# Queries and keys in chunks of 128 columns, diagonals on ScalarE, a second turn on TensorE, and a new order

### What is the reference?

```python
x = x + tanh(g_xattn[0]) * autocorrelation(layernorm(x), ctx, ctx)   # FFTs of 64, 8 largest lags
x = x + tanh(g_ffn[0])   * routed_low_rank(layernorm(x), A, B, Wq, keys)   # 64 experts of rank 8, 16 largest
x = x + tanh(g_xattn[1]) * cross_attention(layernorm(x), ctx)        # 16 heads of 96, 4 key heads
x = x + tanh(g_ffn[1])   * ffn(layernorm(x))                         # 512 -> 1792 -> 512, fp8

def cross_attention(latents, context):
    hidden = concatenate([context, latents], axis=1)
    q, k, v = latents @ Wq.T, hidden @ Wk.T, hidden @ Wv.T     # heads of 96
    return (softmax(q @ k.T / sqrt(96)) @ v) @ Wo.T

def quant_dequant(x):                                           # per row and chunk of 128
    scale = max(amax(abs(chunk)), 0.0001) / 448
    return fp8_e4m3(chunk / scale) * scale

def ffn(X):
    D = gelu(quant_dequant(X) @ quant_dequant(W0).T + bias0)
    return quant_dequant(D) @ quant_dequant(W1).T + bias1
```

### Which lines change?

Wq and Wk are laid out anew on the host: for each group of four heads, three chunks of 128 columns, each one whole head and a third of the fourth. A group's queries are then 3 x 4 matmuls of 128 columns instead of 4 x 4 of 96, and so are the keys; ScalarE copies the three whole heads in one copy and the fourth from three pieces of 32 partitions. The magic number becomes -24: VectorE subtracts the power once (f32 to bf16), and instead of its second operation on the weights TensorE adds u_power times the diagonal into the same bank. The activations keep both VectorE operations, with their signs swapped. The diagonals of the feed-forward activations move from GpSimd, one operation for up to four chunks, to ScalarE, one activation a chunk, and the largest values that they read become float32. The lists of all engines and the order of the transfers are new; of the lists, the transfers, GpSimd's and VectorE's around the second feed-forward tile are shown. TensorE's and ScalarE's lists are rearranged in the same way, from the start of the kernel to its end.

```diff
@@ -28,7 +28,7 @@
 LN_EPS = 1e-5
 GONE = -1e30
 LOWEST_EXPONENT = 2.0 ** -6
-ROUNDER = 24.0
+ROUNDER = -24.0
 
 
 def transform_tables():
...
@@ -329,7 +329,7 @@
             def powers(dve, u):
                 dve.wait_ge(prep_scaled, 2 * u + 2)
                 if u >= 2:
-                    dve.wait_ge(prep_round, u - 1)
+                    dve.wait_ge(prep_T, 2 * (u - 2) + 2)
                 upper = u_x[:, u % XRING, :, :].bitcast(U16).rearrange("p k (c h) -> p k c h", h=2)[:, :, :, 1]
                 mine = u_power[:, u % 2, :, :]
                 dve.tensor_scalar(mine.bitcast(U16), upper, 0x7F80, None, ALU.bitwise_and).then_inc(prep_power, 1)
@@ -340,23 +340,20 @@
                 dve.wait_ge(prep_power, 2 * u + 2)
                 if u >= 2:
                     dve.wait_ge(prep_T, 2 * (u - 2) + 2)
-                dve.tensor_tensor(u_q[:, u % 2, :, :], u_x[:, u % XRING, :, :], u_power[:, u % 2, :, :], ALU.add)\
+                dve.tensor_tensor(u_q[:, u % 2, :, :], u_x[:, u % XRING, :, :], u_power[:, u % 2, :, :],
+                                  ALU.subtract)\
                    .then_inc(prep_add, 1)
 
-            def rounded(dve, u):
-                dve.wait_ge(prep_add, u + 1)
-                dve.tensor_tensor(u_q[:, u % 2, :, :], u_q[:, u % 2, :, :], u_power[:, u % 2, :, :], ALU.subtract)\
-                   .then_inc(prep_round, 1)
-
             def turn(pe, u, half):
-                pe.wait_ge(prep_round, u + 1)
+                pe.wait_ge(prep_add, u + 1)
                 pe.wait_ge(prep_diag, 2 * u + half + 1)
                 if 2 * u + half:
                     pe.wait_ge(prep_T_sb, 2 * u + half)
                 for k in range(KD):
                     c = half * KD + k
-                    last = pe.matmul(bank[7][:, k * P:(k + 1) * P], u_q[:, u % 2, c, :], u_diag[:, u % 2, c, :],
-                                     start=True, stop=True)
+                    to = bank[7][:, k * P:(k + 1) * P]
+                    pe.matmul(to, u_q[:, u % 2, c, :], u_diag[:, u % 2, c, :], start=True, stop=False)
+                    last = pe.matmul(to, u_power[:, u % 2, c, :], u_diag[:, u % 2, c, :], start=False, stop=True)
                 last.then_inc(prep_T, 1)
 
             def turned(act, u, half):
...
@@ -664,10 +661,10 @@
 
         class attn_pe:
             def keys(pe, to, tokens):
-                for g in range(KV):
-                    at = Q + g * HD
+                for m in range(GROUP - 1):
+                    at = Q + m * P
                     for c in range(KD):
-                        last = pe.matmul(to[0:HD, g * P:(g + 1) * P], wqkv[:, c, at:at + HD], tokens(c),
+                        last = pe.matmul(to[:, m * P:(m + 1) * P], wqkv[:, c, at:at + P], tokens(c),
                                          start=(c == 0), stop=(c == KD - 1))
                 return last
 
...
@@ -718,12 +715,11 @@
                         pe.wait_ge(attn_q_sb, n - 1)
                     elif t == 0:
                         pe.wait_ge(updated["mix"], T)
-                for h in heads:
-                    at = (g * GROUP + h) * HD
-                    for c in range(KD):
-                        last = pe.matmul(bank[n % 2][0:HD, h * P:(h + 1) * P], wqkv[:, c, at:at + HD], a_nT[:, c, :],
-                                         start=(c == 0), stop=(c == KD - 1))
-                if heads[-1] == GROUP - 1:
+                at = (g * (GROUP - 1) + m) * P
+                for c in range(KD):
+                    last = pe.matmul(bank[n % 2][:, m * P:(m + 1) * P], wqkv[:, c, at:at + P], a_nT[:, c, :],
+                                     start=(c == 0), stop=(c == KD - 1))
+                if m == GROUP - 2:
                     last.then_inc(attn_q, 1)
 
             def score(pe, t, g):
...
@@ -781,10 +777,16 @@
                     last.then_inc(attn_o, 1)
 
         class attn_act:
+            def keys(act, source, to):
+                source = by_head(source[:, 0:(GROUP - 1) * P])
+                act.copy(to[:, 0:GROUP - 1, :, :], source[0:HD, :, :, :])
+                for m in range(GROUP - 1):
+                    last = act.copy(to[m * THIRD:(m + 1) * THIRD, GROUP - 1, :, :], source[HD:P, m, :, :])
+                return last
+
             def keys_context(act, t):
                 act.wait_ge(attn_kc, t + 1)
-                act.copy(a_k[:, t, :, 1:3, :], bank[6][0:HD, :].rearrange("p (g b s) -> p g b s", b=2, s=SEQ))\
-                   .then_inc(attn_kc_sb, 1)
+                attn_act.keys(act, bank[6], a_k[:, t, :, 1:3, :]).then_inc(attn_kc_sb, 1)
 
             def values_context(act, t):
                 act.wait_ge(attn_vc, t + 1)
...
@@ -812,8 +813,12 @@
                 act.wait_ge(attn_q, n + 1)
                 if n >= 2:
                     act.wait_ge(attn_s, n - 1)
-                act.copy(a_q[:, n % 2, :, :, :].rearrange("p b h q -> p h b q"), by_head(bank[n % 2][0:HD, :]))\
-                   .then_inc(attn_q_sb, 1)
+                source = by_head(bank[n % 2][:, 0:(GROUP - 1) * P])
+                to = a_q[:, n % 2, :, :, :].rearrange("p b h q -> p h b q")
+                act.copy(to[:, 0:GROUP - 1, :, :], source[0:HD, :, :, :])
+                for m in range(GROUP - 1):
+                    last = act.copy(to[m * THIRD:(m + 1) * THIRD, GROUP - 1, :, :], source[HD:P, m, :, :])
+                last.then_inc(attn_q_sb, 1)
 
             def exp(act, t, g):
                 n = t * KV + g
@@ -956,6 +961,23 @@
                     act.wait_ge(ffn_up, t * NG)
                 act.copy(f_xT[:, :, :], bank[5][:, :].rearrange("p (k c) -> p k c", c=P)).then_inc(ffn_xT_sb, 1)
 
+            def diagonal_x(act, t):
+                act.wait_ge(ffn_x, t * FX + 2)
+                if t:
+                    act.wait_ge(ffn_xT, t)
+                for c in range(KD):
+                    last = act.activation(f_xdiag[:, c, :], ident16[:, :], ACT.Copy, scale=f_xlargest[:, c:c + 1])
+                last.then_inc(ffn_xdiag, 1)
+
+            def diagonal(act, t, g):
+                n = t * NG + g
+                act.wait_ge(ffn_d, n * FD + 2)
+                if t:
+                    act.wait_ge(ffn_dT, n - NG + 1)
+                for c in range(*GROUPS[g]):
+                    last = act.activation(f_diag[:, c, :], ident16[:, :], ACT.Copy, scale=f_largest[:, c:c + 1])
+                last.then_inc(ffn_diag, 1)
+
             def gelu(act, t, g):
                 n = t * NG + g
                 a, b = GROUPS[g]
@@ -1023,9 +1045,9 @@
                 if t:
                     dve.wait_ge(ffn_xT, t)
                 done(6)
-                dve.tensor_tensor(f_xq[:, :, :], f_x[:, :, :], f_xpower[:, :, :], ALU.add).then_inc(ffn_x, 1)
+                dve.tensor_tensor(f_xq[:, :, :], f_x[:, :, :], f_xpower[:, :, :], ALU.subtract).then_inc(ffn_x, 1)
                 done(7)
-                dve.tensor_tensor(f_xq[:, :, :], f_xq[:, :, :], f_xpower[:, :, :], ALU.subtract).then_inc(ffn_x, 1)
+                dve.tensor_tensor(f_xq[:, :, :], f_xq[:, :, :], f_xpower[:, :, :], ALU.add).then_inc(ffn_x, 1)
 
             def hidden(dve, t, g):
                 n = t * NG + g
...
@@ -1061,31 +1083,14 @@
                 if t:
                     dve.wait_ge(ffn_dT, n - NG + 1)
                 done(2)
-                dve.tensor_tensor(f_q[:, a:b, :], f_s[:, a:b, :], mine, ALU.add).then_inc(ffn_r, 1)
+                dve.tensor_tensor(f_q[:, a:b, :], f_s[:, a:b, :], mine, ALU.subtract).then_inc(ffn_r, 1)
                 done(3)
-                dve.tensor_tensor(f_q[:, a:b, :], f_q[:, a:b, :], mine, ALU.subtract).then_inc(ffn_r, 1)
+                dve.tensor_tensor(f_q[:, a:b, :], f_q[:, a:b, :], mine, ALU.add).then_inc(ffn_r, 1)
 
             def update(dve, t):
                 dve.wait_ge(ffn_e, t + 1)
                 dve.scalar_tensor_tensor(out=xs[:, t, :], in0=f_e, scalar=gates[:, 3:4],
                                          in1=xs[:, t, :], op0=ALU.mult, op1=ALU.add).then_inc(updated["ffn"], 1)
...
@@ -1162,35 +1167,35 @@
         @block.sync
         def _(sp):
             load.tokens(sp, 0)
+            load.raw(sp, 0)
             load.router_keys(sp)
             load.table(sp, "of_context", "of_context", context_table_loaded)
             load.rows_of_context(sp, 0)
+            load.gate_values(sp)
+            load.table(sp, "of_tokens", "of_tokens", tokens_table_loaded)
             load.tokens(sp, 1)
-            load.table(sp, "of_tokens", "of_tokens", tokens_table_loaded)
-            load.raw(sp, 0)
             load.unit_matrix(sp)
             load.rows_of_context(sp, 1)
             load.table(sp, "lags", "from128_swapped", tables_loaded)
             load.raw(sp, 1)
+            load.w_kv(sp)
             load.context(sp)
-            load.w_kv(sp)
-            load.gate_values(sp)
-            load.experts_b(sp)
             load.raw(sp, 2)
-            load.w_q(sp)
             load.raw(sp, 3)
             load.experts_a(sp)
```

(186 more changed lines are left out.)

264 lines of the change are left out of this document (117 added, 147 removed).

### Where does the old version spend its time?

The page is one execution under the profiler, slowest core; times in us unless marked ns, Lnnn a source line. Parts: engine busy times, 40 slices in busy tenths (PEclk is TensorE's granted clock), DMA queues, the critical chain, the costliest instruction groups (busy, mean ns, idle before and its releaser), DMA issues.

```text
span 194.4 us, 3044 instructions; the slowest of 8 cores (191.2 to 194.4 us)
## 1 busy us (share of the span) xinstructions
PE 168.3 (87%) x986; PEld 118.7 (61%) x986; DVE 160.8 (83%) x337; ACT 118.3 (61%) x342; POOL 51.2 (26%) x65
## 2 busy tenths in 40 slices
PE   1896999989899999998999999999989981295992
PEld 1452694555544599978997868678556441163661
DVE  1379969999999989978959699575999998979981
ACT  2145714704616586995797986885779946246561
POOL 1204000423203376222226222004426046206100
PEclk9999579999999999999999999999999998569699
DMA  5998899720010128980011110000000000000002
GB/s 111 220 316 272 303 311 296 273 62 0 5 54 0 54 54 231 268 311 7 2 19 40 55 47 10 0 0 0 2 5 0 0 0 0 0 0 0 3 0 108
DMA packets 7635, 16.72 MB, mean 86 GB/s; under 512 B 818, under 2 KB 1203, under 8 KB 7620
## 3 DMA queue, kind: packets, MB, share of 16 engines
q1 hardware_dynamic: 7620, 16.53, 27.9%
HBM read 16.00 MB, written 0.52 MB: 85 GB/s over the span
## 4 chain that ended last, share of the span: by engine, by line
PE 43%; DVE 31%; DMA 9%; issue 7%; ACT 5%; SPq 2%; POOL 1%; DVEq 0%; ACTq 0%; POOLq 0%
DMA u_raw<-in_W 9%; PE bank L724 7%; PE bank L779 5%; PE bank L670 5%; PE bank L949 4%; PE bank L580 4%; PE bank L676 3%; DVE wprod L521 3%; PE bank L742 2%; PE bank L919 2%; PE bank L765 2%; PE bank L564 2%; DVE u_q L343 2%; DVE f_q L1064 2%; ACT u_x L325 2%
## 5 line engine op out<-in xcount | busy, mean ns | idle before, releaser
L317 POOL TENSOR_TENSOR u_diag<-ident,u_largest 128x512 bf16<-128x512 bf16 x28 | 33.0, 1184 | 84.9 <-PE bank L358 59.7
L325 ACT ACTIVATE u_x<-u_raw,u_inv 128x128 f32<-128x128 bf16 x112 | 34.9, 395 | 3.0 <-DVE u_inv L308 2.6
L724 PE MATMUL bank<-a_nT,wqkv 128*96 128x128 f32 x256 | 30.1, 273 | 0.5 <-ACT a_nT L798 0.5
L724 PEld LDWEIGHTS bank<-a_nT,wqkv 128*96 128x96 f32 x256 | 28.6, 163 | 1.2 <-ACT a_nT L798 0.6
L779 PE MATMUL bank<-wo,a_o 128*128 128x512 f32 x48 | 22.3, 593 | 0.0
L367 ACT CAST w<-bank 128x512 fp32r<-128x512 f32 x28 | 16.3, 581 | 8.3 <-PE bank L358 8.2
L293 DVE TENSOR_REDUCE u_abs<-u_raw 128x8 bf16<-128x1024 bf16 x14 | 17.0, 1211 | 3.7 <-DMA u_raw<-in_W 3.7
L343 DVE TENSOR_TENSOR u_q<-u_x,u_power 128x1024 bf16<-128x1024 f32 x14 | 18.7, 1341 | 0.1
L358 PE MATMUL bank<-u_diag,u_q 128*128 128x128 bf16 x112 | 11.3, 226 | 3.6 <-ACT w L367 1.8
L335 DVE TENSOR_SCALAR u_power<-u_x 128x1024 uint16<-128x1024 uint16 x14 | 10.6, 756 | 4.4 <-ACT u_x L325 4.4
L358 PEld LDWEIGHTS bank<-u_diag,u_q 128*128 128x128 bf16 x112 | 8.5, 101 | 8.3 <-issue 5.9
(11 more groups left out here) (147 smaller groups left out, 343.5 us busy)
## 6 DMA issues: line engine op xcount, KB each, us to landing
u_raw<-in_W SPq DMA_DIRECT2D x14, 256.0 KB, 3.5
wqkv<-in_Wqkv SPq DMA_DIRECT2D x1, 3072.0 KB, 22.2
wo<-in_Wo SPq DMA_DIRECT2D x1, 3072.0 KB, 15.3
wqkv<-in_Wqkv SPq DMA_DIRECT2D x1, 1536.0 KB, 13.4
low_b<-in_B SPq DMA_DIRECT2D x1, 1024.0 KB, 15.4
low_a<-in_A SPq DMA_DIRECT2D x1, 1024.0 KB, 16.3
a_ctx<-in_ctxT SPq DMA_DIRECT2D x1, 768.0 KB, 9.0
xs<-in_x SPq DMA_DIRECT2D x2, 256.0 KB, 4.0
```

The costliest lines, as they stand in the source:

```text
L317: pool.tensor_tensor(u_diag[:, u % 2, part, :], ident16[:, :].unsqueeze(1).broadcast_to([P, KD, P]), spread(u_largest[:, u, part]), ALU.mu ...
L325: last = act.activation(u_x[:, u % XRING, c, :], u_raw[:, u % RING, c, :], ACT.Copy, scale=u_inv[:, u, c:c + 1])
L724: last = pe.matmul(bank[n % 2][0:HD, h * P:(h + 1) * P], wqkv[:, c, at:at + HD], a_nT[:, c, :], start=(c == 0), stop=(c == KD - 1))
```

### How long did it take before?

| what | value |
|---|---|
| time, median of 3 runs | 198.3 us (196.02 to 198.79) |
| the profiled execution | 196.23 us |
| its span, slowest core | 194.4 us (191.2 to 194.4 over the cores) |
| PE busy | 168.3 us (87%) |
| PEld busy | 118.7 us (61%) |
| DVE busy | 160.8 us (83%) |
| ACT busy | 118.3 us (61%) |
| POOL busy | 51.2 us (26%) |
| chain that ended last | PE 43%, DVE 31%, DMA 9%, issue 7%, ACT 5% |

### Faster or slower?

The kernel now needs 5.9% less time.

The kernel after took 185.69 us (median of 4 runs, 184.92 to 186.45) where the kernel before took 198.55 us beside it: a ratio of 0.9406, 95% interval 0.927 to 0.955. The predicted time was 190.5 us, inside its range of 185 to 196.5, but the gain of 12.9 us is well above the forecast 7.8. The profiled execution took 185.09 us, 11.1 us less than that of before. In some executions, whatever the kernel, the cores of one die are slower than the others and the time is some per cent longer; times here are medians of all executions, while ratios and intervals leave such ones out.

A forecast was written before the change was run, and what follows sets the result against it. The prediction took TensorE to bound the attention and VectorE the stage behind it. From 198.3 us it took 5, 3 and 2 us off and added 2.5 for ScalarE's copies and waits: about 190.5 us, range 185 to 196.5.

The forecast's parts named there:

- work off TensorE in the attention: In the attention: fewer passes for queries and keys, against 3.5 us of added turns, net about 5 us less.
- The price of a pass: TensorE's query and key passes: 109 ns each, hardly depending on whether the weights have 96 or 128 columns.
- The price of the second turns: TensorE's turns of the weights: 112 more at about 0.06 us each cost 6.5 us, some 3.5 in the attention.
- Behind the attention: After the attention: 3 us gained from VectorE's dropped operations, about 2 us there, and from diagonals leaving GpSimd.
- In front: Before the attention: 2 us gained, with a few of VectorE's 14 dropped operations in the crowded first 75 us.
- ScalarE's extra copies and new waits: Mostly in the attention: 12 copies each gain three of 254 ns, 7 to 8 us; with waits, 2 to 3 us lost.
- GpSimd's lateness: Diagonals that GpSimd delivered late held TensorE for 3.6 us; the change moves them to ScalarE.

### Why was the prediction right, and the step that failed?

The forecast was 190.5 us from 198.3; measured were 185.7 from 198.6.

- **Main cause: work off TensorE in the attention, in an order that keeps TensorE busy.** The attention took 95.8 us on one core before and 90.6 after, 5.2 us less; the forecast said about 5. Putting the heads of 96 back into the kernel after, alone, raised the time from a ratio of 0.941 (to the kernel before) to 0.992, to 195.8 us. That is about 10 us, the price of the 96 passes of 109 ns (a float32 matmul is two passes) that three chunks of 128 columns save against four heads of 96. The order is the other half of the cause. These are TensorE's times in the attention on the same core, windows rounded to whole us:

| kernel | attention | TensorE busy | idle |
|---|---|---|---|
| before | 96 us | 93.6 us | 2.4 us |
| new order alone | 99 us | 95.6 us | 3.4 us |
| chunks of 128 alone, old order | 94 us | 86.6 us | 7.4 us |
| three parts, old order | 107 us | 94.8 us | 12.2 us |
| after, but heads of 96 | 98 us | 97.3 us | 0.7 us |
| after | 90 us | 89.0 us | 1.0 us |

Where TensorE is hardly idle, its work is the time of the stage; in the old order the work taken off it mostly came back as idle time. Which of the moved calls does this wasn't tested.
- **The price of a pass was right.** 128 columns cost 112 ns where 96 cost 109. By the Trainium skill, TensorE: Matmul & The Clock Gate, LDWEIGHTS (loading the stationary operand), the load's time grows with its columns; the loads' means do (163 ns for 96, 192 for 128), but the pace of the passes here hardly does.
- **The price of the second turns was right.** The second turn adds each unit's powers by a matmul of its own in place of a VectorE operation. 6.5 us forecast, 6.2 measured (eight matmuls in 0.62 us, four in 0.40). With VectorE's operation put back alone the kernel took 189.4 us, a ratio of 0.968, so the trade pays, though not on every core: at like clocks a core was some 1.7 us quicker without the second turns, but without them more cores ran at a low clock.
- **Behind the attention** the forecast counted 3 us, for work off VectorE and for diagonals that GpSimd delivered late; 3.5 were gained. With the diagonals alone back on GpSimd the median span of a core was 2.9 us longer, partly because there they also stop VectorE (last section). A second thing was not counted: TensorE's granted clock (1.00 at its upper level, 0.50 at its lower). From the attention's end to about the last update it was 0.64 to 0.79 over the cores before and 0.82 to 0.89 after. With the new order alone it was 0.68 to 0.79, as before, and with only the heads of 96 put back 0.81 to 0.89, so the rise goes with the second turns and the moved diagonals, not with the order or the chunks. How the 3.5 us divide between these isn't shown.
- **In front** 2 us were forecast, 1.7 gained.
- **The step that failed: ScalarE's extra copies and new waits "should eat 2 to 3 us".** They ate nothing: ScalarE rose from 118.3 to 136.8 us busy, 24.2 of 25 us in the attention, and TensorE still stood at 25.0 of 25, idle for 1.0 us of the attention where it had been idle for 2.4. Without this term the forecast's sum is 188.3 us. The price was real; in the new lists nothing waits for it. With the chunks alone in the old lists, TensorE did 9.7 us less work on one core (166.8 to 157.1 us busy), that core gained 2.9 us, and the kernel's time did not move (ratio 1.003, 0.995 to 1.010). Part of TensorE's new idle time ended with ScalarE's copies there (1.9 of 4.5 us of waits in 50 us), the rest with VectorE.
- **The forecast took the new lists for a source of waits and the parts for the gain. Neither stands alone.** The new lists without the parts took 200.3 us (ratio 1.017), the parts in the old lists 212.5 us (1.077), both together 0.941. That the attention's 5.2 us meet the forecast's 5 is in part luck: the new order alone made it 3.1 us longer, the parts took 8.3 off. One reason why the parts fail in the old lists is shown: with the second turn on TensorE, VectorE may write the powers of a unit only after the unit two before is turned, and waited 16.8 us for it in the old lists, 1.1 us in the new. With a third buffer there, and three calls moved back to their old places, the time fell by about 4 of the 15 us lost. The rest of the loss was not taken apart. The chunks alone lose nothing there, so it comes with the second turns and the diagonals on ScalarE, and some may come from where these were put in ScalarE's old list.
- **What is left of the 12.9 us.** The stages of one core sum to 10.4 us, the profiled executions differ by 11.1, the medians by 12.9. The interval of the ratio, 0.927 to 0.955, spans 9 to 14.6 us, so these don't contradict each other. The profiled execution of before, 196.23 us, was 2 us below its median.

### What carries over to other kernels?

Where an engine is full, work taken off it is time only if the engines that feed it can keep up at the new pace: nearly the same work off TensorE was worth nothing in the kernel's time in the old order (9.7 us off it, 2.9 us gained on the core that was traced), and about 10 us in an order made for it. So price a part in the order it will run in, and before judging an order by itself, or a part by itself, measure all four corners. When a step moves from one engine to another, look for buffers that now live longer (here u_power), since a new reader turns into a new wait of the writer and of everything behind it in the writer's list.

### What did the runs show of the hardware?

A VectorE operation on four elements a partition took 0.89 us beside a GpSimd operation. These are VectorE's and GpSimd's instructions of the kernel before, in order of time (start us, us):

```profile
149.86 1.04 POOL L1087 TENSOR_TENSOR f_diag<-ident,f_largest 128x512 bf16<-128x512 bf16 x1 [0.89 <-DVE f_largest L1043]
...
150.02 0.89 DVE L1047 TENSOR_TENSOR f_inv<-f_inv,to_fp 128x4 f32<-128x4 f32 x1
```

It ends when GpSimd's does, at 150.91 and 150.90 us. All six of them took 890 ns on average, and 162 ns in the kernel after, where the diagonals are on ScalarE:

```profile
L1047 DVE TENSOR_TENSOR f_inv<-f_inv,to_fp 128x4 f32<-128x4 f32 x6 | 5.3, 890 | 0.2
```

```profile
L1069 DVE TENSOR_TENSOR f_inv<-f_inv,to_fp 128x4 f32<-128x4 f32 x6 | 1.0, 162 | 0.2
```

With nothing but the diagonals put back on GpSimd in the kernel after, the six took 890 ns again. The operation uses nothing that GpSimd's writes. By the Trainium skill, SBUF — State Buffer, SBUF: two separate sides, VectorE and GpSimd share a pair of ports under an exclusive lock, and an operation of VectorE with two inputs from SBUF waits for a GpSimd operation that reads SBUF and began first; the trace agrees, 890 ns against 162. The prediction read GpSimd's lateness from the profile, but not this: 4.3 us of VectorE's time, half at the end of the attention and half behind it, seen only in a mean that is too long for the shape.
